# Edge products on pairs of tiles, with block-diagonal weights, spread indices of empty slots and spins on TensorE, in a four-layer graph network

**Profiler page.** How to read it: one execution, slowest core, us unless ns; L and a number is a source line. 1 busy time by engine, 2 the same in 40 slices (tenths; PEclk the granted TensorE clock), 3 DMA queues, 4 the chain that set the end, 5 groups by cost and what they waited for, 6 DMA issues and landing times. The chain is left out here.

```text
span 9448.3 us, 123988 instructions
## 1 busy us (share of the span) xinstructions
PE 5992.4 (63%) x24765; PEld 3692.1 (39%) x24765; DVE 5755.2 (61%) x13009; ACT 3904.9 (41%) x13323; POOL 5226.2 (55%) x5185
## 2 busy tenths in 40 slices
PE   0000034457777566557888857888889977777777
PEld 0000022234444354335565545333334654444445
DVE  8637623347666443335676634888888765666566
ACT  0000012224444322223444422787778535565564
POOL 5775256666555545665565554555556325555552
PEclk9999996778888755678998976999999758888888
DMA  8110012222222412222222232222222312222223
GB/s 273 28 30 19 13 40 56 54 54 62 59 60 58 54 35 58 54 55 57 59 61 57 58 46 59 72 70 66 68 67 72 46 38 55 57 57 57 57 57 47
DMA packets 658069, 553.58 MB, mean 59 GB/s; under 512 B 338700, under 2 KB 582182, under 8 KB 651894
## 3 DMA queue, kind: packets, MB, share of 16 engines
q0 software_dynamic: 219776, 334.40, 15.6%
q1 hardware_dynamic: 423286, 203.69, 8.0%
q10 hardware_dynamic: 14976, 15.18, 0.6%
HBM read 429.65 MB, written 119.97 MB: 58 GB/s over the span
## 5 line engine op out<-in xcount | busy, mean ns | idle before, releaser
L713 POOL DMA_INDIRECT arena<-node_table,arena x3536 | 3547.2, 1003 | 2838.8 <-issue 1623.9
L1099 PE MATMUL bank<-arena 128*128 128x384 f32 (+2 forms) x7040 | 3088.1, 565 | 260.1 <-ACT arena L906 89.9
L1099 PEld LDWEIGHTS bank<-arena 128*128 128x128 f32 x7040 | 1361.5, 209 | 1159.7 <-issue 646.5
L1494 DVE TENSOR_TENSOR arena<-arena,bank 128x384 f32 (+2 forms) x1760 | 1016.5, 578 | 1001.8 <-remote 660.6
L906 ACT ACTIVATE arena<-arena 128x64 f32<-128x64 f32 x6188 | 1576.0, 340 | 1.5
L634 POOL DMA_INDIRECT rows_by_dst<-arena x780 | 799.0, 1024 | 552.5 <-issue 312.3
L860 ACT ACTIVATE arena<-bank 74x256 f32<-74x256 f32 x667 | 254.4, 381 | 1852.0 <-remote 1132.1
L659 POOL DMA_INDIRECT rows_by_src<-arena x782 | 784.9, 1004 | 379.5 <-issue 270.9
L894 ACT ACTIVATE arena<-arena 128x160 f32<-128x160 f32 x2652 | 915.2, 419 | 26.3 <-DMA arena<-node_table,arena 26.3
L1088 PE MATMUL bank<-arena 64*128 64x192 f32 (+1 forms) x5304 | 691.8, 382 | 236.5 <-issue 109.5
L1460 DVE TENSOR_TENSOR arena<-bank,arena 128x256 f32<-128x256 f32 x884 | 371.2, 420 | 719.0 <-remote 591.3
(11 more groups left out here) (163 smaller groups left out, 7436.2 us busy)
## 6 DMA issues: line engine op xcount, KB each, us to landing
arena<-node_table,arena POOLq DMA_INDIRECT x3536
arena<-rows_by_dst SPq DMA_DIRECT2D x667, 80.0 KB
arena<-rows_by_src SPq DMA_DIRECT2D x222, 142.0 KB
rows_by_src<-arena SPq DMA_DIRECT2D x30, 1024.0 KB
arena<-in_edge_attr_dram SPq DMA_DIRECT2D x195, 128.0 KB
rows_by_dst<-arena SPq DMA_DIRECT2D x17, 1024.0 KB, 16.4
node_table<-arena SPq DMA_DIRECT2D x196, 80.0 KB
rows_by_dst<-arena POOLq DMA_INDIRECT x782
```

The lines of the kernel that those rows point to most:

```text
L713: pool.indirect_dma_start(out=b["gath"][s][:, u, :], out_offset=None, in_=table, in_offset=bass.IndirectOffsetOnAxis(ap=b["rows"][s].bitca ...
L1099: ins = pe.matmul(bank[:, 6 + j, 0:c["aw"]], Sx[:, 2 * j + g, :], X[:, 2 * j + g, 0:c["aw"]], start=g == 0, stop=g == 1)
L1494: dve.tensor_tensor(a, a, sm, ALU.add).then_inc(summed, 1)
```

**Timings so far.**

| what | value |
|---|---|
| time, median of 3 | 9415.25 us (9367.66 to 9457.41) |
| profiled execution | 9450.19 us, span 9448.3 us |
| PE busy | 5992.4 us (63%) |
| VectorE (DVE) busy | 5755.2 us (61%) |
| GpSimd (POOL) busy | 5226.2 us (55%) |
| ScalarE (ACT) busy | 3904.9 us (41%) |
| granted TensorE clock, mean | 0.845 of full speed |
| DMA | mean 59 GB/s |

**Task.**

```python
f0 = x0 @ Wl1_0 * a * inv8                      # nodes, scalars
f1 = einsum('num,uv->nvm', x1, Wl1_1) * a * inv32   # nodes, vectors
h = silu(edge_scalars @ Wfc1 / 4)               # edges
w0, w1, w2, w3 = split(h @ Wfc2 / 8)            # 192 weights an edge: 64, 64, 32, 32
e0, e1 = f0[edge_src], f1[edge_src]
...                                             # products of w, e0, e1 and sh0, sh1
out = segment_sum(products, edge_dst)           # then linear layers, residual
```

**Change tried.**

- Gathers, products, edge weights and sums work on pairs of tiles. Rows are still loaded by quads, in a ring of four; gathered rows have a ring of four pairs, `X`, one-hot and edge weights two pairs. ScalarE's scaled copies `E0` (`cA`, `cB` in layer 2) go from two quads to four pairs, and ScalarE no longer waits for free products before it writes them.
- In layers 0, 2 and 3 one matmul with the block-diagonal weights `w2` (128 rows) makes the edge weights of both tiles of a pair, instead of one matmul on 64 rows for each tile. The hidden state lies in the same layout as before. Layer 3 runs two quads ahead instead of three.
- The empty slots' gather index is a multiple of 29 that varies by slot, instead of 0.
- In layers 1 and 2 VectorE zeroes the sums tile by tile in the node stage; GpSimd had done it in one memset.
- TensorE makes extra matmuls on constants ("spins"): 9 ahead of the barrier behind the norm, one a tile in the node stages of layers 1 to 3, 5 at the end of the edge stages, and one a tile in the output stage of layer 2. Their results are not used.

```diff
-            b["gath"] = [cut(4, D) for _ in range(4)]
-            b["X"] = [cut(4, c["xw"]) for _ in range(2)]
-            b["S"] = [cut(4, P) for _ in range(2)]
-            b["esh"] = [cut(4, 3, V) for _ in range(2)]
-            b["dot"] = [cut(4, V) for _ in range(2)]
+            b["gath"] = [cut(2, D) for _ in range(4)]
+            b["X"] = [cut(2, c["xw"]) for _ in range(2)]
+            b["S"] = [cut(2, P) for _ in range(2)]
+            b["esh"] = [cut(2, 3, V) for _ in range(2)]
+            b["dot"] = [cut(2, V) for _ in range(2)]
             if L == 2:
 
-                b["cA"], b["cB"] = ([cut(4, 3, V) for _ in range(2)] for _ in range(2))
-                b["cC"] = [cut(4, 3, V) for _ in range(2)]
+                b["cA"], b["cB"] = ([cut(2, 3, V) for _ in range(4)] for _ in range(2))
+                b["cC"] = [cut(2, 3, V) for _ in range(2)]
             else:
-                b["E0"] = [cut(4, D) for _ in range(2)]
+                b["E0"] = [cut(2, D) for _ in range(4)]
...
+            def prefill(rows, blank, landed):
+                per, n = SLOTS // P, blank.shape[1]
+                slots = rows.rearrange("(p r) w -> p r w", p=P)
+                for k in range(0, per, n):
+                    m = min(n, per - k)
+                    sp.dma_start(slots[:, k:k + m, :], blank[:, 0:m, :]).then_inc(landed, 16)
+
+            sp.wait_ge(blank_set, 1)
+            prefill(rows_d, blank_d, prefilled_d)
...
+                    if L == 3:
+                        pool.memset(b["agg"], 0.0)
...
-                def gather(s, k_rows, k_free, r):
-                    pool.wait_ge(rows_in[s], k_rows)
+                def gather(rs, q, s, k_rows, k_free):
+                    pool.wait_ge(rows_in[q], k_rows)
                     pool.sem_inc(pool_steps, 1)
                     pool.wait_ge(prod_free, k_free)
                     pool.sem_inc(pool_steps, 1)
-                    for u in range(4):
+                    for g in range(2):
+                        u = 2 * (rs % 2) + g
                         col = c["rows"]["idx"]
                         pool.indirect_dma_start(
-                            out=b["gath"][s][:, u, :], out_offset=None, in_=table,
-                            in_offset=bass.IndirectOffsetOnAxis(ap=b["rows"][s].bitcast(I32)[:, u, col:col + 1], axis=0),
+                            out=b["gath"][s][:, g, :], out_offset=None, in_=table,
+                            in_offset=bass.IndirectOffsetOnAxis(ap=b["rows"][q].bitcast(I32)[:, u, col:col + 1], axis=0),
                         ).then_inc(gath_in[s], 16)
+
+                def gather_iteration(i, r):
+                    for k in range(8):
+                        gather(k, k // 2, k % 4, i * 16 + 16 * (rows_base(L, k // 2) + 1), i * 8 + ((PAIRS + 1) * L + k + 1))
                         if r is not None:
-                            send(s, u, r)
-
-                def gather_iteration(i, r):
-                    for s in range(4):
-                        gather(s, i * 16 + 16 * (rows_base(L, s) + 1), i * 4 + ((QUADS + 1) * L + s + 1), r)
+                            for j in range(HC // 2):
+                                send(k // 2, HC // 2 * (k % 2) + j, r)
 
...
-                def act_scale(q, i, k_free):
-
-
-                    s, gs = q % 2, q % 4
-                    act.wait_ge(gath_in[gs], i * 64 + 64 * (gath_base(L, gs) + 1 + q // 4))
-                    act.wait_ge(prod_free, k_free)
+                def act_scale(n, i):
+
+
+                    gs, q = n % 4, (n // 2) % 4
+                    act.wait_ge(gath_in[gs], i * 64 + 32 * (gath_base(L, gs) + 1 + n // 4))
                     sh = c["rows"]["sh"]
-                    for u in range(4):
-                        G = b["gath"][gs][:, u, :]
-                        col = lambda m: b["rows"][gs][:, u, sh + m:sh + m + 1]
+                    for g in range(2):
+                        G = b["gath"][gs][:, g, :]
+                        col = lambda m: b["rows"][q][:, 2 * (n % 2) + g, sh + m:sh + m + 1]
                         if L == 2:
-                            act.activation(b["cA"][s][:, u, 2, :], G[:, 64:96], ACT.Copy, scale=col(1))
-                            ins = act.activation(b["cB"][s][:, u, 0, :], G[:, 128:160], ACT.Copy, scale=col(1))
+                            act.activation(b["cA"][gs][:, g, 2, :], G[:, 64:96], ACT.Copy, scale=col(1))
...
+                        act_last(2 * q, i * 8 + (PB + 2 * q + 1))
+                        act_scale(2 * q + 1, i)
+                        act_turn(q % 2, i * 4 + (QB + q + 3))
                         if L == 3:
-                            act_hidden2(q % 2, i * 4 + (q + 3))
-                        act_hidden((q + ahead) % 2, i * 4 + (QB + q + ahead + 1))
-                act_last(0, PB + QUADS + 1)
+                            act_hidden2((q + 1) % 2, i * 4 + (q + 2))
+                        act_last(2 * q + 1, i * 8 + (PB + 2 * q + 2))
...
+            def spin(bk, n, cols=512):
+
+                for _ in range(n):
+                    pe.matmul(bank[:, bk, 0:cols], ident, const[:, 0:cols], start=True, stop=True)
+
+            SPIN_PRE, SPIN_POST = {1: 256, 2: 128, 3: 192}, {2: 256}
...
+                    pe.wait_ge(ln_b, 2 * L)
+                    spin(2, 9)
...
+                        if L in SPIN_PRE:
+                            spin(2, 1, SPIN_PRE[L])
...
-                def edge_weights(par, k_hidden, k_free):
+                def edge_weights(rp, par, s, k_hidden, k_free):
 
                     pe.wait_ge(hidden_sb, k_hidden)
                     pe.wait_ge(prod_free, k_free)
-                    for v in range(2):
+                    if L == 1:
                         for g in range(2):
-                            W = w_bank(par)[:, v, g, 0:wn]
-                            if L == 1:
-                                ins = pe.matmul(W, b["hT"][par][0:100, 2 * v + g, :], b["w2"][0:100, :], start=True, stop=True)
-                            else:
-                                half = slice(64 * g, 64 * g + 64)
-                                ins = pe.matmul(W, b["hT"][par][half, v, :], b["w2"][half, wn * g:wn * g + wn],
-                                                start=True, stop=True, tile_position=(64 * g, 0))
+                            ins = pe.matmul(bank[:, 2 + s, wn * g:wn * g + wn], b["hT"][par][0:100, 2 * rp + g, :], b["w2"][0:100, :],
+                                            start=True, stop=True)
+                    else:
+                        ins = pe.matmul(bank[:, 2 + s, 0:2 * wn], b["hT"][par][:, rp, :], b["w2"], start=True, stop=True)
                     ins.then_inc(w_ready, 1)
 
-                def sums(s, j, k_x, k_free):
-
-                    pe.wait_ge(x_ready, k_x)
-                    pe.wait_ge(copies_done, k_x)
+                def sums(s, k_x, k_free):
+
+                    pe.wait_ge(x_ready, k_x + 8)
+                    pe.wait_ge(copies_done, k_x + 8)
                     pe.wait_ge(summed, k_free)
                     X, Sx = b["X"][s], b["S"][s]
                     for g in range(2):
-                        ins = pe.matmul(bank[:, 6 + j, 0:c["aw"]], Sx[:, 2 * j + g, :], X[:, 2 * j + g, 0:c["aw"]], start=g == 0, stop=g == 1)
+                        ins = pe.matmul(bank[:, 4 + 2 * s, 0:c["aw"]], Sx[:, g, :], X[:, g, 0:c["aw"]], start=g == 0, stop=g == 1)
                     ins.then_inc(sums_ready, 1)
 
...
+                        nq = (q + 2) % 4
+                        turn(nq, q % 2, i * 16 + 16 * (rows_base(L, nq) + (1 if q < 2 else 2)), i * 4 + (QB + q + 2))
...
+                            second_layer((q + 1) % 2, i * 4 + (q + 2))
...
+                        edge_weights(1, q % 2, 1, i * 4 + (QB + q + 1), i * 8 + (PB + 2 * q + 4))
...
+                        first_layer(q % 2, i * 4 + (QB + q + 3), i * 4 + (QB + q + 2))
+                        edge_weights(0, (q + 1) % 2, 0, i * 4 + (QB + q + 2), i * 8 + (PB + 2 * q + 5))
+                        sums(1, i * 8 + (PB + 2 * q + 2), i * 8 + (PAIRS * L + 2 * q + 2))
+                pe.wait_ge(turned_sb, QB + QUADS + 2)
+                spin(0, 5)
...
+                        if L in SPIN_POST:
+                            spin(6, 1, SPIN_POST[L])
...
+            row = const[:, NC_STEP:NC_STEP + 1]
+            for blank, r in ((blank_d, ROW_D), (blank_s, ROW_S)):
+
+                n = blank.shape[1]
+                ins = dve.tensor_scalar(blank[:, :, r["idx"]:r["idx"] + 1].bitcast(I32), iota[:, 0:n].rearrange("p (c o) -> p c o", o=1),
+                                        row, 29.0, ALU.add, ALU.mult)
+            ins.then_inc(blank_set, 1)
...
+                    if L in (1, 2):
+                        dve.tensor_copy(agg_tile(L, t), tri[:, 0:1].to_broadcast([P, c["aw"]]))
...
+                def products(rp, q, gs, s, k_gath, k):
 
                     dve.wait_ge(gath_in[gs], k_gath)
-                    s = gs % 2
```

(77 more changed lines are left out.)

128 lines of the change are left out of this document (45 added, 83 removed).

**Predicted.** Four edge stages fill about 7,000 of 9,415 us with no engine full, VectorE and TensorE coming close in the third layer. Terms +350 +150 -350 -100 -130 -50 = -130, and 20 us less for zeroing, give 9265 us, range 8900 to 9600.

**After the run.** Run time went down by 3.3%.

The changed kernel takes 9103.55 us (median of 10, 9083.57 to 9122.69) against 9409.65 us for the kernel before (median of 10): a ratio of 0.9666, 95% interval 0.9641 to 0.9691. That is 306 us less, where the prediction had 150 less. The time lies in the stated range and the direction is right; the size is not.

The account below looks back on a forecast made before the run.

Parts of the forecast that it names:

- the price of smaller VectorE operations: All four edge stages: about five more VectorE operations a quad cost 0.4 us, or 350 us over 880 quads.
- the zeroing: Zeroing of the sums, which leaves GpSimd: 20 us gained.
- the price of the full-height matmuls: Edge weights, three layers: 0.7 us more a quad, 460 us of TensorE, about 150 on the path in the third layer.
- the scaling and the handoff: Edge stages: most of VectorE's 421.7 us wait for ScalarE's scaling goes, 350 us gained; the finer handoff gains another 100.
- the way to a slower kernel: Edge stages: two-quad gathered-row ring spreads stalls, heavier TensorE and VectorE set the pace; 9,650 us; slower by over 1%: 0.30.
- the spins: After the third layer and in part of the other node stages: raising TensorE's 0.50 clock gains about 130 us.
- the spread indices: Tails of the edge stages, DMA share 0.62: spreading the empty slots' gather indices gains only about 50 us.

**Why the prediction was right about the direction and wrong about the size.**

**The main cause.** Handing the edges on by pairs of tiles instead of quads is the largest part of the gain: with that alone (with the smaller rings that go with it, and VectorE's zeroing of the sums) the kernel took 9254.95 us against 9474.96 us for the kernel before on the same chip, 220 us less, where the whole change gave 306 (ratios of 0.9773 and 0.9666). By the traces 135 us of this lie in the edge stages, 77 in layer 2 and 41 in layer 3, but only 2 and 16 in layers 0 and 1; the rest lies ahead of and between them. The other 148 us of the edge stages' gain of 282 come only with the other edits on top of pairs. Two of them were taken out of the changed kernel one at a time: with half-height matmuls for the edge weights instead of one block-diagonal matmul the edge stages took 92 us more, and with ScalarE's order, wait and buffers as before 35 to 49 us more than in the two kernels beside it.

In layers 2 and 3 pairs take waits of VectorE away. Its lines in the rows are: 1460 (1454 after the change), the first product, which needs the edge weights of TensorE; 1468, and 1465 in layer 2, the operations that need ScalarE's scaled copies; and 1494 (1484 after), which adds TensorE's sums. The waits view of the kernel before, 1,000 us of layer 2's edge stage (us, times, longest), says what VectorE waited for:

```profile
DVE arena L1465 <- ACT arena L892: 77.3, 44, 5.3
DVE arena L1460 <- remote: 25.6, 14, 4.9
```

and of 900 us of layer 3's:

```profile
DVE arena L1460 <- remote: 103.5, 31, 8.3
DVE arena L1468 <- ACT arena L894: 78.6, 73, 2.9
```

In the changed kernel the waits for ScalarE are gone from both stages. In layer 3 a part of them comes back as waits for the edge weights, which grew from 119 to 204 us of the 900 us, while those for the sums fell from 115 to 56. These are the longest, in 1,000 us of layer 2's and, below the dots, 900 us of layer 3's:

```profile
DVE arena L1454 <- PE bank L1080: 15.9, 8, 3.1
...
DVE arena L1454 <- remote: 115.6, 44, 4.8
DVE arena L1454 <- PE bank L1080: 70.6, 59, 3.5
```

The windows view has the busy time beside it, of before (layer 2, then layer 3):

```profile
6100.00:7100.00 1000.00, 868.32 (x3446) 392.78 (x3447) 849.30 (x2150) 793.28 (x3155) 577.77 (x575) 0.96 0.26 68
...
8300.00:9200.00 900.00, 694.56 (x3015) 420.73 (x3014) 557.98 (x1378) 540.37 (x1880) 499.41 (x503) 0.88 0.23 57
```

and of after:

```profile
6000.00:7000.00 1000.00, 965.38 (x3067) 407.25 (x3065) 975.22 (x3678) 847.73 (x3371) 752.29 (x614) 0.99 0.26 72
8000.00:8900.00 900.00, 741.65 (x2640) 449.90 (x2639) 638.65 (x2378) 568.37 (x1983) 517.57 (x529) 0.93 0.22 60
```

and of pairs alone (layer 2, then layer 3):

```profile
6000.00:7000.00 1000.00, 917.46 (x3668) 409.25 (x3665) 974.75 (x3668) 845.81 (x3363) 751.19 (x612) 0.98 0.28 72
...
8100.00:9000.00 900.00, 767.33 (x3036) 439.65 (x3036) 619.53 (x2283) 551.93 (x1905) 485.19 (x507) 0.87 0.24 58
```

VectorE has 15 operations a quad in layer 2 and 11 in layer 3 before, 24 and 18 on pairs, so its counts give the quads, and with them, per quad:

| VectorE, us a quad | length | busy | idle |
|---|---|---|---|
| layer 2, before | 6.98 | 5.93 | 1.05 |
| layer 2, pairs alone | 6.54 | 6.38 | 0.17 |
| layer 2, after | 6.52 | 6.36 | 0.16 |
| layer 3, before | 7.18 | 4.45 | 2.73 |
| layer 3, pairs alone | 7.10 | 4.89 | 2.21 |
| layer 3, after | 6.81 | 4.83 | 1.98 |

Layer 2's gain is all from pairs: no longer waiting, VectorE is busy 6.36 of 6.52 us a quad and sets the length. In layer 3 pairs alone take 0.52 us of idle time away and cost 0.43 of busy time; the block-diagonal weights and ScalarE's order bring the rest.

**Right as a sum, with luck: the price of smaller VectorE operations.** The prediction put 0.4 us a quad and 350 us in all on them. VectorE's busy time rose by 0.43 us a quad in layer 2, by 0.38 in layer 3, and by 351 us in the whole kernel (some 40 of them the zeroing, 98 operations of about 0.4 us). Two errors cancel in this: the prediction counted about five more operations a quad, and there are nine more in layer 2 and seven in layer 3; and with 6695 more records in the kernel each added 52 ns, where the prediction had 80. The same operation took 561 ns on 384 columns and 363 on 192, so 165 ns of it do not shrink; one reason that less was added is that records overlap (two of 348 ns on end take 0.61 us in the timeline of before). The Trainium skill says in "VectorE: DVE Perf Modes", section "The TRN2 errata — SBUF-src ops pay a fixed extra latency per instruction", that VectorE operations that read SBUF carry a fixed time besides the one that grows with the columns; the trace agrees, by these 165 ns. That the 350 us are also time of the kernel is shown only for layer 2, where VectorE sets the length; elsewhere it has idle time left.

**Wrong: the price of the full-height matmuls.** The prediction charged 150 us for replacing half-height by full-height matmuls, since TensorE seemed to lie on layer 2's path. This is the step that was furthest off. TensorE's recorded time did grow about as forecast, from 691.8 to 1215.1 us (523 us, where the prediction had 460), but alone on quads the replacement changed the time by a ratio of 0.9966 (0.9932 to 1.0000), and put back in the changed kernel the half-height form was 53 to 96 us slower. So on pairs the term has the other sign: in layer 2 the half-height form took 1443 us against 1435 while VectorE was nearly full (146.26 of 150 us), and TensorE's records of busy time were no measure of what that form costs. A possible reason, which no run here isolates: beside the half-height form the unchanged sum matmuls took longer, on quads 3088.1 us instead of 2997.9 and on pairs 3225.3 instead of 3063.3, and half-height and full-height matmuls alternate twice as often on pairs as on quads. The Trainium skill says in "TensorEngine Tiling (Array Packing)", section "Key Properties", that a change of tiling mode drains TensorE; that agrees with the sign, and no trace here shows a drain as such.

**Wrong: the scaling and the handoff.** The prediction gave 350 us to ScalarE's four buffers and to the wait for free products that it no longer makes, and 100 us to the finer handoff. VectorE's idle time before the operation that needs the scaled copies did fall from 562.1 us to 0.0, but its idle time before the first product rose from 719.0 to 1162.7. And it was not the buffers or the wait: with buffers, wait and order put back in the changed kernel only 36 to 40 us were lost, and with pairs alone 33.4 us of that idle time were left. By the program's order the removed wait could never be the last one: by then ScalarE has waited for the first products of the piece before, which VectorE makes after it has freed the products that this wait asks for. What counted was the size of the piece. The likely way: on quads ScalarE had the copies and scalings of four tiles to do before VectorE could go on (four copies in 1.06 us and four scalings in 1.38 us in the timeline of layer 0's edge stage before); on pairs it has half of that, and can have it done while VectorE works on the pair before. The finer handoff was the larger term, and the buffers the smaller.

**It did not come: the way to a slower kernel.** The prediction's strongest way to the other side was that gathered rows now have a ring of two quads instead of four, so that stalls reach every engine. GpSimd does wait for free products now (986.6 us ahead of its gathers), but VectorE waited for gathered rows for only 34.6 us in the changed kernel, against 69.7 before, and every edge stage got shorter.

**Wrong: the spins.** 130 us were expected from spins, extra matmuls on TensorE that bring its clock up. The stretch from layer 2 to 3 gave 50 us (306 to 256) and the last stretch 9 (104 to 95); between layers 2 and 3 the granted clock was 0.92 instead of 0.51. But the spins in the node stages of layers 1 and 2 cost 31 and 18 us. In layer 1's the clock stayed at 0.50 over 100 us in which TensorE was busy 97.56. Without any spin the kernel took 9105.74 us: net nothing.

**Wrong: the spread indices.** 50 us were expected from gathering different rows instead of row 0 for the empty slots; with row 0 put back in the changed kernel it took 9100.99 us. The DMA share of 0.62 in the tail was read as a brake. On pairs it was none: with row 0 the share was 0.60 over the last 100 us instead of 0.22, and 55 gathers started in them against 57. On quads this was not tried.

**About right: the zeroing.** 20 us were expected from VectorE zeroing the sums instead of GpSimd. The stretches from layer 0 to 1 and from 1 to 2 are 27 and 16 us shorter than before in the changed kernel without spins, and 17 and 12 with pairs alone; this fits GpSimd's memset, which took 15.8 us in the first of them, but was not tried by itself.

In sum: the edge stages were forecast at 0 net (+350 +150 -350 -100 -50) and gave -282, the rest at -150 and gave about -60. That the total was off by only 156 us is partly luck: the charge for the full-height matmuls was some 200 to 250 us too high, and the spins and the indices were credited with 180 us that did not come.

**What to carry to other kernels.**

Where several engines hand pieces to each other in a ring and none is full, count the idle time of the engine that comes nearest to being full, and price a finer piece by it: here halving the piece cost VectorE 0.4 us of fixed time a quad and took 0.5 to 0.9 us of waiting away in two layers; in the two others it gained 2 and 16 us a stage, next to nothing. Look also where the waiting goes: a part of what one wait gave back was spent in the next. Before crediting a removed wait or an added buffer, check by the program's order whether that wait could ever have been the last one. Spins on TensorE paid only where the clock did come up; judge them stage by stage, as gains and losses cancelled here.

**What was not expected of the hardware.**

- With TensorE busy 97.56 of 100 us in the node stage of layer 1, the granted clock stayed at 0.50 (1.2 GHz), while with spins in the output stage of layer 2 and the node stage of layer 3 it went from 0.51 to 0.92 of full speed on average.
- Gathers of one and the same row nearly tripled the DMA engines' busy share (0.60 against 0.22 in the last 100 us of an edge stage) at about the same rate of gathers (55 against 57), and without any effect on the time.
- VectorE often waits for TensorE's results at a time at which the trace has no record that could have released it; it marks these waits "remote". Some matmul records can be missing from a trace, and how much of this that explains is not known. In layer 3 the longest was 8.3 us before the change and 4.8 us after it, and in the changed kernel they make 579.8 us before one VectorE operation alone. What holds the results back is open; no run here isolates it, and it is the largest part of VectorE's idle time that is left.
